# Self-attention with weights divided before they are turned and value products in column tiles, and a front with paired LayerNorm chains

### What does this kernel compute?

```python
shift_a, scale_a, gate_a, shift_m, scale_m, gate_m = split(silu(c) @ W_mod + b_mod, 6)
q, k, v = split((ln(x) * (1 + scale_a) + shift_a) @ W_qkv + b_qkv, 3)      # 16 heads of 32
a = softmax(q @ k.T * 32 ** -0.5) @ v                                      # 100 x 100 per head
x = x + gate_a * (a @ W_proj + b_proj)
q_c = ln(x) @ W_qc + b_qc
k_c, v_c = split(ln(context) @ W_kvc + b_kvc, 2)
x = x + (softmax(q_c @ k_c.T * 32 ** -0.5) @ v_c) @ W_cproj + b_cproj      # 100 x 722 per head
x = x + gate_m * (gelu((ln(x) * (1 + scale_m) + shift_m) @ W_mlp1 + b_mlp1) @ W_mlp2 + b_mlp2)
```

### What does the change do?

In self-attention ScalarE takes the exponentials straight from the scores, one instruction per head and sequence, with the scaled negative maximum as bias and the row sums as a second output. VectorE inverts the sums and multiplies the weights by them (`weigh`) ahead of the transposes. `pv` now runs once for four heads: v is the stationary operand, each head has its own 32 columns of the array, and the result comes with features as rows, so that `aturn` is gone. The low part of the keys (`klow`) is a step of its own, a unit later. In the front the first `prewarm` has 11 matmuls for 18, the context's tiles are normalised in three chains of two, both low parts of the value weights are made on VectorE (one was GpSimd's), and the first value products go by halves of the weights. `mod` 2 and 3 stand one product earlier than their `modturn`.

```diff
-POOL_SPLITS = [("v", 0), ("k", 0), ("k", 1)] + [(c, half) for c in range(1, MC, 2) for half in range(2)]
+POOL_SPLITS = [("k", 0), ("k", 1)] + [(c, half) for c in range(1, MC, 2) for half in range(2)]
...
-CTX_CHAINS = (slice(0, EARLY_TILES), slice(EARLY_TILES, CT), slice(0, CT))
+CTX_CHAINS = (slice(0, EARLY_TILES), slice(EARLY_TILES, 2 * EARLY_TILES), slice(2 * EARLY_TILES, CT), slice(0, CT))
...
-    s.append(("prewarm", 18))
+    s.append(("prewarm", 11))
     s += [("ctx_st", 0, t) for t in range(EARLY_TILES)] + [("ctx_chain", 0)] + [("ctx_norm", 0, t) for t in range(EARLY_TILES)]
     s.append(("ctx_st", 0, EARLY_TILES))
     s += [("T", 0, t) for t in range(EARLY_TILES)] + [("prewarm", 6)]
     high("v")
-    s += [("ctx_st", 0, t) for t in range(EARLY_TILES + 1, CT)] + [("split", "v", 0)]
-    s += [("Vhigh", 0, t) for t in range(EARLY_TILES)] + [("Vlow", 0, t, 0) for t in range(EARLY_TILES)]
-    s += [("ctx_chain", 1)] + [("ctx_norm", 0, t) for t in (2, 3)] + [("split", "v", 1), ("T", 0, 2), ("T", 0, 3), ("mod", 0)]
+    s += [("split", "v", 0), ("ctx_st", 0, 3), ("split", "v", 1)]
+    s += [("Vhigh", 0, t, half) for half in range(2) for t in range(EARLY_TILES)] + [("Vlow", 0, t, 0) for t in range(EARLY_TILES)]
+    s += [("ctx_chain", 1)] + [("ctx_norm", 0, t) for t in (2, 3)]
     for t in range(EARLY_TILES):
         s += [("Vlow", 0, t, 1), ("V", 0, t)]
-    s += [("ctx_norm", 0, 4), ("ctx_norm", 0, 5)]
+    s += [("T", 0, 2), ("T", 0, 3), ("mod", 0)]
+    s += [("ctx_st", 0, 4), ("ctx_st", 0, 5), ("ctx_chain", 2), ("ctx_norm", 0, 4), ("ctx_norm", 0, 5)]
     v = [values(0, t) for t in range(CT)]
-    s += v[2][:1] + [("T", 0, 4)] + v[2][1:] + [("modturn", 0), ("mod", 1)] + v[3][:1] + [("T", 0, 5), ("x_ln",)] + v[3][1:]
-    s += [("modturn", 1)] + v[4] + [("xturn", 0), ("xturn", 1)] + v[5]
-    s += [("qk", 0), ("qk", 1), ("qk", 2), ("qk", 3), ("sv", 0), ("sv", 1), ("mod", 2), ("modturn", 2)]
+    s += v[2] + [("modturn", 0)] + v[3][:3] + [("T", 0, 4)] + v[3][3:] + [("T", 0, 5), ("mod", 1), ("x_ln",)]
+    s += v[4] + [("modturn", 1)] + v[5][:2] + [("xturn", 0), ("xturn", 1)] + v[5][2:]
+    s += [("qk", 0), ("qk", 1), ("qk", 2), ("qk", 3), ("sv", 0), ("mod", 2), ("sv", 1), ("modturn", 2)]
     split("k")
-    s += [("scores", 0), ("qk", 4), ("ctx_st", 1, 0), ("scores", 1), ("ctx_st", 1, 1), ("qk", 5), ("ctx_st", 1, 2),
-          ("qk", 6), ("ctx_st", 1, 3), ("qk", 7), ("ctx_st", 1, 4), ("ctx_st", 1, 5), ("mod", 3), ("modturn", 3)]
+    s += [("scores", 0), ("qk", 4), ("ctx_st", 1, 0), ("scores", 1), ("ctx_st", 1, 1), ("weigh", 0), ("qk", 5), ("ctx_st", 1, 2),
+          ("qk", 6), ("ctx_st", 1, 3), ("mod", 3), ("qk", 7), ("ctx_st", 1, 4), ("ctx_st", 1, 5), ("modturn", 3)]
     for u in range(SELF_UNITS):
         s.append(("pt", u))
         if u + 2 < SELF_UNITS:
             s.append(("scores", u + 2))
-        s += keys(0, u // 2, u % 2)
-        if u % 2:
-            s.append(("kstack", 0, u // 2))
+        if u + 1 < SELF_UNITS:
+            s.append(("weigh", u + 1))
         if u >= 1:
-            s.append(("pv", u - 1))
-        if u >= 3 and u % 2:
-            s.append(("aturn", (u - 3) // 2))
-        if u == 3:
-            s.append(("key_rows",))
+            s.append(("klow", 0, (u - 1) // 2, (u - 1) % 2))
         if u < RSQRT_PARTS:
             s.append(("ctx_rs", 1, u))
         else:
             s += [("ctx_norm", 1, t) for t in {3: (0,), 4: (1,), 5: (2,), 6: (3, 4), 7: (5,)}[u]]
-    s += [("T", 1, 0), ("proj", 0), ("pv", SELF_UNITS - 1), ("T", 1, 1), ("proj", 1), ("aturn", FC - 1), ("proj", 2), ("T", 1, 2),
-          ("T", 1, 3), ("proj", 3), ("T", 1, 4), ("T", 1, 5)]
+        s += keys(0, u // 2, u % 2)
+        if u % 2:
+            s += [("kstack", 0, u // 2), ("pv", u // 2)]
+        if u == 3:
+            s.append(("key_rows",))
+    s.append(("klow", 0, FC - 1, 1))
+    s += [("T", 1, 0), ("proj", 0), ("proj", 1), ("T", 1, 1), ("proj", 2), ("T", 1, 2), ("proj", 3), ("T", 1, 3), ("T", 1, 4), ("T", 1, 5)]
 
...
                 at_t, n = TILES[t]
                 piece = ("V", bt, t)
                 out = bank[0:n, BANK_OF[piece], :]
-                freed(BEFORE[piece])
-                pe.wait_ge(sm["t_lo"], CT * bt + t + 1)
-                for k in range(FC):
-                    if t == 0 and k % 2 == 0:
-                        pe.wait_ge(sm["w_hi"], NTH_ROUND[("split", "v", k // 2)])
+                if half == 0:
+                    freed(BEFORE[piece])
+                    pe.wait_ge(sm["t_lo"], CT * bt + t + 1)
+                if t == 0:
+                    pe.wait_ge(sm["w_hi"], NTH_ROUND[("split", "v", half)])
+                for k in range(half * FC // 2, (half + 1) * FC // 2):
                     pe.matmul(out, c_hi[:, k, at_t:at_t + n], w("v", "hi")[:, k, :], start=(k == 0), stop=False)
                     pe.matmul(out, c_lo[:, k, at_t:at_t + n], w("v", "hi")[:, k, :], start=False, stop=False)
...
-                    pe.wait_ge(sm["sub_done"], u - 1)
+                    pe.wait_ge(sm["exp_done"], u - 1)
...
-                pe.wait_ge(sm["exp_done"], u + 1)
+                pe.wait_ge(sm["p_weighed"], 2 * u + 2)
                 if u == 0:
-                    pe.wait_ge(sm["qk_copied"], 2 * FC)
+                    pe.wait_ge(sm["qk_copied"], 2 * FC - 1)
                 else:
                     pe.wait_ge(sm["p_copied"], u)
...
             elif kind == "pv":
-                u, = arg
-                f, pair = divmod(u, 2)
-                pe.wait_ge(sm["p_copied"], u + 1)
-                pe.wait_ge(sm["pool_set"], 1)
-                if u == 0:
+                f, = arg
+                pe.wait_ge(sm["p_copied"], 2 * f + 2)
+                if f == 0:
                     pe.wait_ge(sm["qk_copied"], 2 * FC)
+                    pe.wait_ge(sm["sv_copied"], B)
                 else:
-                    pe.wait_ge(sm["att_ready"], u)
-                for m in range(4):
-                    i, bt = divmod(m, B)
-                    mm = pe.matmul(bank[0:N, 5, m * (HD + 1):(m + 1) * (HD + 1)], prob_t[u % 2][:, m, :],
-                                   v_self[:, bt, HPF * f + 2 * pair + i, :], start=True, stop=True)
+                    pe.wait_ge(sm["att_added"], f)
+                for bt in range(B):
+                    for j in range(HPF):
+                        head = HPF * f + j
+                        mm = pe.matmul(bank[j * HD:(j + 1) * HD, 5, cols(bt)], v_self[:, bt, head * HD:(head + 1) * HD],
+                                       prob_t[j // 2][:, B * (j % 2) + bt, :], start=True, stop=True, tile_position=(0, j * HD))
                 mm.then_inc(sm["pv_mm"], 1)
-            elif kind == "aturn":
-                f, = arg
-                pe.wait_ge(sm["att_ready"], 2 * f + 2)
-                for bt in range(B):
-                    mm = pe.transpose(bank[:, at, cols(bt)], att[:, bt, f * P:(f + 1) * P], ident[0:N, 0:N])
-                mm.then_inc(sm["att_turned"], 1)
...
-                act.wait_ge(sm["sub_done"], u + 1)
-                act.activation(prob[u % 2][:], prob[u % 2][:], ACT.Exp, scale=SCALE).then_inc(sm["exp_done"], 1)
+                pair = u % 2
+                act.wait_ge(sm["top_done"], 2 * u + 2)
+                if u >= 2:
+                    act.wait_ge(sm["p_turned"], u - 1)
+                else:
+                    act.wait_ge(sm["t_mm"], CT)
+                for m in range(4):
+                    i, bt = divmod(m, B)
+                    last = act.activation(prob[pair][:, m, :], bank[0:N, 2 * pair + i, cols(bt)], ACT.Exp, scale=SCALE,
+                                          bias=top[:, pair, 1, m:m + 1], accum_out=recip[:, pair, 0, m:m + 1])
+                last.then_inc(sm["exp_done"], 1)
             elif kind == "pt":
                 u, = arg
                 act.wait_ge(sm["p_turned"], u + 1)
                 if u >= 2:
-                    act.wait_ge(sm["pv_mm"], u - 1)
...
-            elif kind == "aturn":
+            elif kind == "pv":
                 f, = arg
-                act.wait_ge(sm["att_turned"], f + 1)
+                act.wait_ge(sm["pv_mm"], f + 1)
                 if f == 0:
                     act.wait_ge(sm["qk_mm"], 2 * FC)
                     act.wait_ge(sm["sv_mm"], B)
-                act.activation(att_t[:, f, :], bank[:, at, 0:T], ACT.Identity, bias=b("v", f)).then_inc(sm["att_added"], 1)
+                act.activation(att_t[:, f, :], bank[:, 5, 0:T], ACT.Identity, bias=b("v", f)).then_inc(sm["att_added"], 1)
...
                 ctx_normalise(*arg)
             elif kind == "split":
@@ -1179,11 +1185,16 @@
                 dve.wait_ge(sm["t_hi"], NTH[step])
                 dve.tensor_tensor(c_lo[:, :, at_t:at_t + n], bank[:, at, :].rearrange("p (c s) -> p c s", c=FC)[:, :, 0:n],
                                   c_hi[:, :, at_t:at_t + n].bitcast(F32), ALU.subtract).then_inc(sm["t_lo"], 1)
-            elif kind == "K":
```

(109 more changed lines are left out.)

### What did one profiled run look like?

One profiled execution on the slowest core, in us unless ns is written; L12 is line 12 of the kernel. 1 busy time (PEld: TensorE's weight loads), 2 busy tenths in 40 slices (PEclk: granted clock), 3 DMA queues, 4 the chain that ended last, 5 costly groups with the idle time before them and its releaser, 6 DMA issues.

```text
span 247.7 us, 5587 instructions; the slowest of 8 cores (246.1 to 247.7 us)
## 1 busy us (share of the span) xinstructions
PE 231.5 (93%) x2178; PEld 207.4 (84%) x2178; DVE 153.6 (62%) x375; ACT 108.8 (44%) x236; POOL 60.9 (25%) x62
## 2 busy tenths in 40 slices
PE   1999999999999999999989999999999978999992
PEld 1976779368999999799978999888988768999991
DVE  1677370157576465733296897766578677787744
ACT  2043343064435444032216555445463765687631
POOL 0030000057100000100003453334362009646501
PEclk9999999999999999999999999999999999999999
DMA  6999999910046656503603566982980499000002
GB/s 169 258 312 370 339 305 336 346 62 3 0 116 150 122 95 151 127 14 99 185 1 90 137 151 177 233 256 81 380 241 9 148 296 296 28 3 0 0 3 66
DMA packets 13775, 38.10 MB, mean 154 GB/s; under 512 B 2838, under 2 KB 5014, under 8 KB 12062
## 3 DMA queue, kind: packets, MB, share of 16 engines
q1 hardware_dynamic: 13318, 37.64, 52.2%
q10 hardware_dynamic: 432, 0.11, 0.3%
HBM read 26.95 MB, written 0.41 MB: 110 GB/s over the span
## 4 chain that ended last, share of the span: by engine, by line
PE 88%; DVE 5%; ACT 3%; DMA 2%; issue 1%; DVEq 0%
PE bank L287 11%; PE bank L790 7%; PE bank L910 5%; PE bank L620 5%; PE bank L294 5%; PE bank L606 4%; PE bank L765 4%; PE bank L621 4%; PE bank L622 4%; PE bank L608 4%; PE bank L607 4%; PE bank L819 4%; PE bank L575 3%; PE bank L635 2%; PE bank L911 2%; PE bank L721 2%
## 5 line engine op out<-in xcount | busy, mean ns | idle before, releaser
L1400 POOL TENSOR_TENSOR sums<-probs 128x300 f32<-128x300 f32 x28 | 23.5, 839 | 59.0 <-ACT probs L1028 59.0
L1269 DVE TENSOR_REDUCE neg_top<-bank 100x1 f32<-100x724 f32 x32 | 28.7, 908 | 10.7 <-PE bank L765 10.7
L1028 ACT ACTIVATE probs<-bank 128x300 f32<-128x300 f32 x64 | 23.4, 418 | 22.8 <-PE bank L790 20.4
L790 PEld LDWEIGHTS bank<-q_stack,k_stack 104*128 104x128 f32 x192 | 24.3, 185 | 1.4 <-issue 1.1
L790 PE MATMUL bank<-q_stack,k_stack 104*128 104x100 f32 x192 | 24.7, 265 | 0.0
L1377 POOL TENSOR_TENSOR mlp_lo<-mlp_raw,mlp_hi 128x512 fp32r<-128x512 f32 x16 | 21.2, 1346 | 9.4 <-ACT mlp_hi L932 9.4
L620 PE MATMUL bank<-c_hi,wk_hi 128*128 128x362 f32 (+1 forms) x64 | 23.0, 360 | 0.4 <-DVE k_lo L1186 0.4
L621 PE MATMUL bank<-c_lo,wk_hi 128*128 128x362 f32 (+1 forms) x64 | 21.0, 329 | 0.0
L622 PE MATMUL bank<-c_hi,wk_lo 128*128 128x362 f32 (+1 forms) x64 | 21.0, 327 | 0.0
L910 PE MATMUL bank<-h_parts,mlp_hi 128*128 128x400 f32 x64 | 20.1, 367 | 0.7 <-DVE h_parts L1331 0.7
L294 PE MATMUL bank<-m_parts,mlp_hi 128*128 128x400 f32 x60 | 18.6, 364 | 0.0
(11 more groups left out here) (176 smaller groups left out, 515.7 us busy)
## 6 DMA issues: line engine op xcount, KB each, us to landing
mlp_raw<-in_w_mlp_dram SPq DMA_DIRECT2D x16, 512.0 KB, 8.2
mod_raw<-in_w_chunks_dram SPq DMA_DIRECT2D x6, 1024.0 KB, 14.7
k_stack<-k_hi SPq DMA_DIRECT2D x48, 90.2 KB, 2.1
c_raw<-in_ctx_dram SPq DMA_DIRECT2D x10, 256.0 KB, 5.3
k_stack<-k_lo SPq DMA_DIRECT2D x24, 90.2 KB, 2.1
k_stack<-k_hi_late SPq DMA_DIRECT2D x16, 90.2 KB, 3.7
wv_raw<-in_w_chunks_dram SPq DMA_DIRECT2D x2, 512.0 KB, 7.5
wq_raw<-in_w_chunks_dram SPq DMA_DIRECT2D x1, 1024.0 KB, 17.0
```

The source lines that it names most:

```text
L790: mm = pe.matmul(bank[0:n, TS_BANK + t // 3, (t % 3) * N:(t % 3 + 1) * N], k_stack[:, head, at_t:at_t + n], q_stack[:, head % HPF, head // ...
L1269: dve.tensor_reduce(neg_top[:, h:h + 1], bank[0:N, M_BANKS[h % 2]:M_BANKS[h % 2] + 2, 0:HALF], AX.XY, ALU.max, negate=True).then_inc(sm["n ...
```

### How fast was the old version?

| | before |
|---|---|
| median of 3 runs | 249.54 us (249.53 to 249.68) |
| the profiled execution | 249.48 us |
| its span on the slowest core | 247.7 us (cores 246.1 to 247.7) |
| TensorE matmul busy | 231.5 us, 93% |
| VectorE busy | 153.6 us, 62% |
| ScalarE busy | 108.8 us, 44% |
| GpSimd busy | 60.9 us, 25% |
| share of TensorE in the chain that ended last | 88% |

### What was expected?

The prediction took TensorE to bound the kernel, so gains are TensorE work removed or waits closed: 249.5 - 4.0 (self-attention) - 1.0 (modulation waits) - 2.3 (front) = 242.2 us, range 240.5 to 244.8.

### What happened to the run time?

Change in run time: -2.1%.

The kernel takes 244.10 us after the change, the median of 10 runs, for 249.64 us of the kernel before beside it: a ratio of 0.9786, 95% interval 0.9762 to 0.9811. The forecast was 242.2 us, range 240.5 to 244.8. Two of the runs after (267 us) and one of those before (269.5 us), in which some cores had a lower granted clock, are left out of the ratio.

The account below looks back on a forecast made before the run.

Parts of the forecast that it names:

- The value product's price: Self-attention: four value products of 16 records at 0.4 to 0.5 us each, 1.9 us replacing 5.9; net about 4.0 us.
- The modulation rows: Self-attention: both 0.5 us TensorE waits at the modulation row's turns close, with sv(1) and qk(7) between; 1.0 us.
- ScalarE and VectorE stay hidden, since they are busy 12.4 and 17.4 of 29.4 us: Self-attention softmax: four smaller exponentials per unit and a product over 400 columns were expected to add no time.
- The front's 2.3 us: Front: 11 warm-up matmuls for 18 start transposes, weight rounding and first value product about 2.3 us earlier; other pieces keep pace.
- The gains reach the end: Behind the front and self-attention: TensorE is full there, so both places' gains should reach the end, giving 242.2 us.
- The way to slower: Self-attention: exponentials, reciprocal and product outlast key products by 1 us per unit, front gains nothing; about 252 us, chance 0.04.

Follow-up runs that it names:

- two variants measured beside it: Kernel after with key-weight split ahead of sv(0) and GpSimd's addition held back: 248.79 us; kernel before with 11 warm-up matmuls for 18: 255.71 us.

### Why the forecast held, and which of its steps failed

The change makes the kernel 5.5 us faster, 244.1 for 249.6 us (ratio 0.9786, interval 0.9762 to 0.9811). The forecast was 242.2 us with a range up to 244.8; direction and range held, and the gain was over-counted by 1.8 us, 7.3 for 5.5.

**The main cause.** Less TensorE work in self-attention gives the larger share: with the new self-attention alone, and the front as before, the kernel took 246.0 us (0.9856). TensorE limits that stretch (before the change it was busy 29.2 of the 29.4 us from 60.6 to 90.0), and its work became less: a value product of two heads, then turned, became one of four heads in four column tiles whose result needs no turn. By the timelines 8 x 0.64 us of products and 4 x 0.2 us of turns, 5.9 us, became 4 x 0.49 = 2.0 us. The form of the product was not run apart from the rest of the new softmax, but the sum closes: 3.9 us less work and 1.0 us less waiting for the modulation rows, less the 1.3 us that VectorE came to be late by (shown below), make 3.6; the stretch from the first q product to the turn of x1 went from 63.2 to 59.5 us on the mean of the cores. The Trainium skill, TensorEngine Tiling (Array Packing), section "When to Use Tiling", names this turn of operands: with 32 columns on the moving side, swap the operands and tile the columns four times. The trace agrees: the new form's 16 matmul records took 0.49 us, where the old form's 8 took 0.64.

**The value product's price, right.** The forecast read it from the modulation product, which has the same tiled form (32 records in 1.05 us): 0.4 to 0.5 us each. Measured 0.49.

**The modulation rows, right.** The forecast was that two waits of TensorE for the modulation row, 0.5 us each, go when another product stands between. Both went. One stood between the first q product and the first scores, a stretch of 14.2 us before and 13.7 after. The other stood between the first scores and the first transposes of weights, where nothing was left of the gain, 8.58 us before and 8.75 after, since VectorE was late there (the next point); with that lateness removed it was 8.10 us.

**"ScalarE and VectorE stay hidden, since they are busy 12.4 and 17.4 of 29.4 us", wrong.** This step, which put the cost of the new softmax at nothing, is 1.3 of the 1.8 us over-counted. Exponentials in four pieces were indeed hidden. But the new softmax has VectorE read and write SBUF where it had read the score banks, at a moment when GpSimd splits the key weights and adds the gated bias. A scaled maximum of 100x4 numbers took 1.46 us, until GpSimd's instruction ended, for 0.17 alone, and the weights' product 1.82 for 0.58. With GpSimd's split moved ahead and its addition held back until the last value product, every one of them took 0.17 and 0.58 us, both new waits of TensorE (0.41 us for a q, 0.46 us for the weights) were gone, the stretch from the first q product to the turn of x1 took 58.2 us for 59.5, and the kernel 242.75 us (0.9719, 0.9693 to 0.9745). The share of busy time could not show it: GpSimd is busy only a quarter of the span. Nor could the kernel before: there the same GpSimd work ran beside a softmax that read the banks, and did not lengthen it. GpSimd and VectorE before the change:

```profile
54.24 4.68 POOL L1377 TENSOR_TENSOR wk_lo<-wk_raw,wk_hi 128x1024 fp32r<-128x1024 f32 x2
```

```profile
55.41 0.57 DVE L1227 TENSOR_TENSOR prob<-bank,top 100x400 f32<-100x400 f32 x1
```

**The front's 2.3 us, somewhat too large, and wrong in giving it all to the warm-up.** The forecast gave them to the shorter warm-up and let the paired chains merely keep pace. The whole front measured 2.0 us on the mean of the cores; alone, with self-attention as before, it made the kernel 247.6 us (0.9924) and ended 1.85 us earlier. The warm-up alone, cut to 11 matmuls in the kernel before, left it at 249.3 us (0.9983). The first value product started 1.1 us earlier, but the front ended only 0.4 us earlier, as TensorE then waited up to 1.3 us for the third and fourth context tile, whose normalisation stood behind a chain over four tiles and so behind the statistics of the fifth and sixth. The shorter warm-up exposes that chain, and the rest of the front, paired chains among it, takes the wait away; the two have to come together. What each of the other pieces (pairs, weight halves, low parts on VectorE) is worth alone was not run. Some 0.6 us of the whole front's gain are won behind the first value product, 0.4 of them in TensorE's busy time: on core 3 TensorE was busy 22.5 us from there to the first q product before and 22.1 after, with 163 records in both.

The size was read from the slowest core, whose first value product started at 15.02 us, when the mean of the eight was 13.83. Its own rows give 2.2 us (12.37 less 10.16), and they assume that nothing behind the warm-up changes. The warm-up became 1.7 us shorter on the mean and the first value product started 1.4 us earlier: the eight transposes between took 1.04 us on every core before and 1.04 to 1.44 after, on three cores TensorE waited 0.2 to 0.4 us for the normalised tiles, and on two the wait for the rounded weights grew from 0.4 to 0.9 and 1.0 us.

**"The gains reach the end", right.** From the turn of x1 to the end it is 146.7 us in the kernel before and after, and 146.7 and 146.8 with each part alone.

**The way to slower** (exponentials and products outlasting the key products by 1 us in each of eight units) did not happen: VectorE was late in the first units only, while GpSimd worked; from the third unit on a scaled maximum took 0.17 us.

### What carries over to other kernels?

Before an operation moves to VectorE, look at what GpSimd does in the same microseconds and where the operands lie: an instruction between SBUF tensors can wait for a whole GpSimd instruction, however small it is (here a scaling of 100x4 numbers and a product of two SBUF tensors did, the reciprocal and the statistics did not), while those that read the score banks did not wait. Moving a GpSimd step in the program's order holds nothing back unless a wait comes with it. When a delay is cut from the start of a pipeline, find the next instruction that starts on the last of several inputs: here 1.5 us off the warm-up alone were worth 0.4 us, and with the rest of the front changed too, the splitting of that chain among it, 1.85 us.

### What was unexpected?

- One and the same instruction on 100x4 numbers took 0.17, 1.00 or 1.46 us, by what GpSimd did beside it.
- Four exponentials of 100x100 with their sums, each followed by a read of the accumulator, took 1.4 us of ScalarE (52.27 to 53.69 us) for 0.54 us of one over 100x400. It cost nothing at the end: with GpSimd out of the way TensorE had no wait for them.
- In one set of runs the kernel before took 256.0 us for 249.6, and two variants measured beside it had a granted clock of 0.86 from 40 to 60 us on a core that had 1.00 there otherwise; what brought it on is open.
